# A graph network kernel: setup phase and node phase merged into one

**Trace summary.** How to read it: one execution, slowest core, us unless ns; L and a number is a source line. 1 busy time by engine, 2 the same in 40 slices (tenths; PEclk the granted TensorE clock), 3 DMA queues, 4 the chain that set the end, 5 groups by cost and what they waited for, 6 DMA issues and landing times. The chain is left out here.

```text
span 2807.4 us, 47067 instructions
## 1 busy us (share of the span) xinstructions
PE 2320.0 (83%) x9899; PEld 1825.9 (65%) x9900; DVE 1798.2 (64%) x2968; ACT 1123.0 (40%) x2375; POOL 1410.9 (50%) x1634
## 2 busy tenths in 40 slices
PE   1997777777777778772599999989999975999998
PEld 0555555545555455551388888867888865888887
DVE  7566777777677777777899999973444447222222
ACT  0213322323222222221588888753545430333332
POOL 2006777777777777772255555440000001677776
PEclk9998777788778887776699999999999987999999
DMA  6228999999999999990599999735111110344444
GB/s 145 87 95 289 339 337 343 337 338 340 338 338 336 339 340 338 342 337 27 163 294 295 293 296 295 255 94 175 52 49 52 49 43 16 60 71 71 71 71 60
DMA packets 449490, 576.36 MB, mean 205 GB/s; under 512 B 47634, under 2 KB 382820, under 8 KB 449334
## 3 DMA queue, kind: packets, MB, share of 16 engines
q0 software_dynamic: 90928, 258.36, 30.8%
q1 hardware_dynamic: 248440, 208.62, 23.7%
q10 hardware_dynamic: 110094, 109.07, 11.1%
HBM read 425.17 MB, written 150.71 MB: 205 GB/s over the span
## 5 line engine op out<-in xcount | busy, mean ns | idle before, releaser
L556 POOL DMA_INDIRECT x_or_keys<-kv_table,k_stage x832 | 790.0, 949 | 259.5 <-issue 226.3
L707 PE MATMUL q_ps<-r,onehotT 128*128 x1664 | 572.5, 504 | 102.7 <-ACT onehotT L636 101.2
L707 PEld LDWEIGHTS q_ps<-r,onehotT 128*128 128x128 f32 x1664 | 399.0, 252 | 188.7 <-issue 120.3
L1013 PE MATMUL sum_ps<-x_or_keys 128*128 128x264 f32 x1984 | 444.2, 388 | 20.3 <-DVE x_or_keys L966 20.3
L1013 PEld LDWEIGHTS sum_ps<-x_or_keys 128*128 128x128 f32 x1984 | 378.6, 191 | 85.7 <-DVE x_or_keys L966 20.5
L575 DVE TENSOR_TENSOR x_or_keys<-x_or_keys,ep_ps 128x1024 f32<-128x1024 f32 x208 | 253.4, 1218 | 243.6 <-DMA x_or_keys<-kv_table,k_stage 237.1
L642 ACT COPY k_stage<-src 128x4 int32 x204 | 39.4, 193 | 710.0 <-DVE x_or_keys L575 702.7
L966 DVE TENSOR_TENSOR x_or_keys<-x_or_keys 128x1024 f32<-128x1024 f32 x248 | 301.2, 1215 | 2.9 <-DMA x_or_keys<-v_by_step 2.9
L582 DVE TENSOR_TENSOR x_or_keys<-x_or_keys,q_ps 128x1024 f32<-128x1024 f32 x208 | 252.6, 1214 | 52.5 <-PE q_ps L707 52.1
L691 PE MATMUL ep_ps<-we,ef 128*128 128x64 f32 x832 | 158.3, 321 | 146.3 <-DVE x_or_keys L575 138.2
L933 ACT ACTIVATE far_v<-iota_row,place_v 128x128 bf16<-128x128 f32 x744 | 242.5, 388 | 60.6 <-POOL place_v L953 40.9
(11 more groups left out here) (271 smaller groups left out, 3103.7 us busy)
## 6 DMA issues: line engine op xcount, KB each, us to landing
x_or_keys<-v_by_step SPq DMA_DIRECT2D x248, 512.0 KB, 4.8
v_by_step<-x_or_keys ACTq DMA_DIRECT2D x208, 512.0 KB
ef<-in_ef_t SPq DMA_DIRECT2D x832, 32.0 KB
x_or_keys<-kv_table,k_stage POOLq DMA_INDIRECT x832
kv_table<-x_or_keys SPq DMA_DIRECT2D x50, 256.0 KB, 2.0
expert_w<-in_E POOLq DMA_DIRECT2D x2, 4096.0 KB, 22.9
x_or_keys<-in_x SPq DMA_DIRECT2D x1, 6400.0 KB, 27.3
xs_o<-in_x SPq DMA_DIRECT2D x25, 256.0 KB, 2.7
```

The lines of the kernel that those rows point to most:

```text
L556: nc.gpsimd.indirect_dma_start(out=k[:, p, s, :], out_offset=None, in_=a.kv_d, in_offset=bass.IndirectOffsetOnAxis(ap=stage[:, p, s:s + 1] ...
L707: last = nc.tensor.matmul(q_ps[p % 2][:, s * D:(s + 1) * D], onehotT[:, p % 2, s, :], g.q[:, bass.ds(win, 1), :].rearrange("p o d -> p (o ...
L1013: last = nc.tensor.matmul(sum_ps[r][:, 0:ACC], onehot[:, r, s, :], v[:, r, s, :], start=(s == 0), stop=(s == UNIT - 1))
```

**Old kernel.**

| | before |
|---|---|
| median of 3 runs | 2804.79 us (2804.07 to 2807.49) |
| profiled execution | 2809.2 us, span 2807.4 us |
| busy TensorE, VectorE | 83%, 64% of the span |
| busy ScalarE, GpSimd | 40%, 50% of the span |
| setup phase | 0 to 59.69 us |
| node phase | 59.69 to about 214 us |

**Task.**

```python
def _edge_attention(xn, edge_index, ef, ew, Wq, bq, Wk, bk, Wv, bv, We, be, Wo, bo):
    n = xn.shape[0]
    q = (xn @ Wq + bq).reshape(n, H, DH)
    k = (xn @ Wk + bk).reshape(n, H, DH)
    v = (xn @ Wv + bv).reshape(n, H, DH)
    src, dst = (edge_index[0], edge_index[1])
    ep = ef @ We + be
    scores = jnp.einsum('ehd,ehd->eh', q[dst], k[src] + ep[:, None, :]) * scale
    scores = scores * ew[:, None]
    ...
xn = _layernorm(x, ln1_g, ln1_b)        # x here is _layernorm(x) of the input
attn_out = _edge_attention(xn, ...)
x = x + alpha * attn_out
...
```

**Modification.** One function, `front_phase`, takes the place of both. x is loaded in four parts (windows 0 to 6, 7 to 13, 14 to 33, 34 to 49), with the weights between the second and the third. Statistics and norm are made for the first 14 windows, then the loop over the windows starts; on VectorE, ScalarE and TensorE it is partly unrolled, and the rest of the statistics, the late norm, the tables and the keys are placed between the windows. The norm's weights are applied by ScalarE and no longer by VectorE. Small transfers of the tables go from GpSimd's queue. The gathered ends of the edges lie in the buffer of the scores and no longer in that of q. One PSUM buffer, no longer two, takes the turned keys.

```diff
+def front_phase(nc, g, a):
+    FIRST = 14
+    PARTS = ((0, 7), (7, FIRST), (FIRST, 34), (34, WINDOWS))
+    COUNT_TRIP = 12
+    TURN_FROM = 40
...
         @block.sync
         def _(sp):
+            def load_x(n):
+                part = slice(*PARTS[n])
+                sp.dma_start(xs[:, part, :], x_w[:, part, :]).then_inc(x_in[n], 16)
+            load_x(0)
+            load_x(1)
...
+            sp.dma_start(wqkv[:], a.wqkv.rearrange("(c p) n -> p c n", p=P)).then_inc(w_in, 16)
+            sp.dma_start(bqkv[:], bcast(a.bqkv, [P, 3 * D])).then_inc(w_in, 16)
+            sp.dma_start(be[:], bcast(a.be, [P, DH])).then_inc(w_in, 16)
+            load_x(2)
+            load_x(3)
             sp.dma_start(last_i[:], bcast(a.last_dst, [P, EDGE_TILES])).then_inc(loaded, 16)
-            sp.dma_start(g.xs, a.x.rearrange("(w p) d -> p w d", p=P)).then_inc(x_in, 16)
...
         @block.vector
+            def take(w):
+                u = w % 2
+                dve.wait_ge(qkv_ready, w + 3)
+                nc.vector.tensor_tensor(g.q[:, w, :], qk_ps[u][:, 0:D], bqkv[:, 0:D], ALU.add)
+                if w >= 2:
+                    dve.wait_ge(kv_out[u], w // 2 * 16)
+                nc.vector.tensor_tensor(kv[:, u, 0:D], qk_ps[u][:, D:2 * D], bqkv[:, D:2 * D], ALU.add)
+                nc.vector.tensor_tensor(kv[:, u, D:2 * D], v_ps[u][:, 0:D], bqkv[:, 2 * D:3 * D],
+                                        ALU.add).then_inc(qkv_taken, 1)
...
+            stats_of(*PARTS[0])
+            stats_of(*PARTS[1])
+            variance_of(early)
+            first_norm(early, 1)
+            second_norm(early, 2)
             dve.wait_ge(w_in, 80)
...
+            for w in range(WINDOWS):
+                take(w)
+                if w < 4:
+                    stats_of(FIRST + 5 * w, FIRST + 5 * w + 5)
+                elif w < 8:
+                    stats_of(18 + 4 * w, 22 + 4 * w)
+                elif w == 8:
+                    variance_of(late)
+                elif w == 9:
+                    first_norm(late, 3)
+                elif w == 10:
+                    second_norm(late, 4)
+                elif w == 11:
+                    exits()
+                elif 12 <= w < 12 + SCOLS:
+                    tiles_below(w - 12)
+                elif w == 19:
+                    tiles_and_windows()
+                elif w == 20:
+                    steps_of_windows(0, 4)
+                elif w == 21:
+                    steps_of_windows(4, SCOLS)
+                elif w == 26:
+                    groups_of_windows()
+                elif w == 27:
+                    group_offsets()
+                elif w in (28, 29):
+                    groups_in(w - 28)
+                elif w == 30:
+                    group_tables()
+                elif w == 32:
+                    places_of_edges(0, 4)
+                elif w == 33:
+                    places_of_edges(4, SCOLS)
+                elif w == 34:
+                    edges_of_window()
+                elif w == 35:
+                    keys_of_edges()
+                elif w == 36:
+                    sources_of_edges()
+                elif TURN_FROM <= w < TURN_FROM + SCOLS:
+                    take_turned(w - TURN_FROM)
...
         @block.scalar
+            def gain(w, u):
+                act.wait_ge(xn_turned, w + 3)
+                act.wait_ge(qkv_ready, w + 1)
+                for c in range(KC):
+                    last = nc.scalar.activation(xT[:, u, c, :], tp[u][:, c * P:(c + 1) * P], ACT.Identity,
+                                                bias=b1[:, c:c + 1], scale=g1[:, c:c + 1])
+                last.then_inc(xT_ready, 1)
+            def steps(first, end):
+                with act.Fori(first // 2, end // 2) as i:
+                    for u in range(2):
+                        w = i * 2 + u
+                        gain(w + 1, 1 - u)
                         norm(w + 2, u)
...
         @block.tensor
+            def turn_edges(c):
+                pe.wait_ge(laid, 3)
+                if c >= 1:
+                    pe.wait_ge(evac, c)
+                for n, rows in enumerate((key_g, srcf_g, ew_g)):
+                    nc.tensor.transpose(tp_s[:, n * P:(n + 1) * P], rows[:, c, :], g.ident[:]).then_inc(turned, 1)
...
             turn(0, 0)
+            trips(0, COUNT_TRIP)
+            pe.wait_ge(counted, 1)
+            nc.tensor.matmul(count_ps[:, 0:TABLE_WINDOWS], ones_p[:], each, start=True, stop=True).then_inc(counts_in, 1)
+            trips(COUNT_TRIP, TURN_FROM // 2)
+            for w in range(TURN_FROM, WINDOWS):
+                if w + 1 < WINDOWS:
+                    turn(w + 1, (w + 1) % 2)
+                project(w, w % 2)
+                if w < TURN_FROM + SCOLS:
+                    turn_edges(w - TURN_FROM)
```

More of the change, by code:

```diff
@@ L266, in scales @@
                                    ALU.mult, ALU.mult).then_inc(mv_ready, 1)
-def node_phase(nc, g, a):
-    HALF = WINDOWS // 2
+def front_phase(nc, g, a):
[3 more added lines that the diff above has]
+    TURN_FROM = 40
     with ExitStack() as ctx:
         t = Tools(nc, ctx)
+        SPAN = SCOLS * P
+        places = g.scores[:, 0:STEPS, :].rearrange("p s h -> p (s h)")
+        ends_g = places[:, 0:2 * SPAN].bitcast(i32).rearrange("p (c e) -> p c e", c=SCOLS)
+        ew_g, srcf_g, key_g = (places[:, (2 + n) * SPAN:(3 + n) * SPAN].rearrange("p (c e) -> p c e", c=SCOLS)
+                               for n in range(3))
+        exit_step, below = (places[:, 5 * SPAN + n * EDGE_TILES:5 * SPAN + (n + 1) * EDGE_TILES] for n in range(2))
+        dst_g, src_g = ends_g[:, :, 0:P], ends_g[:, :, P:2 * P]
+        last_i, iota_tile = t.sb("last_i", [P, EDGE_TILES], i32), t.sb("iota_tile", [P, EDGE_TILES])
+        iota_p, iota_step = t.sb("iota_p", [P, 1]), t.sb("iota_step", [P, SCOLS])
+        tile_f, win_f, win_base = t.sb("tile_f", [P, SCOLS]), t.sb("win_f", [P, SCOLS]), t.sb("win_base", [P, SCOLS])
+        tile_i, win_i = t.sb("tile_i", [P, SCOLS], i32), t.sb("win_i", [P, SCOLS], i32)
+        relb_g = t.sb("relb_g", [P, SCOLS, P], bf16)
+        windows = t.sb("windows", [P, 8, TABLE_WINDOWS])
+        windows_i = t.sb("windows_i", [P, TABLE_WINDOWS], i32)
+        counts, last_group, offset, total = (windows[:, n, :] for n in range(4))
+        scratch, each, ones_w = windows[:, 4, :], windows[:, 5, :], windows[:, 6, :]
+        ones_p = t.sb("ones_p", [P, P])
+        no_rows = t.sb("no_rows", [P, 2, D])
+        of_group, base_f = t.sb("of_group", [P, GCOLS]), t.sb("base_f", [P, GCOLS])
+        of_group_i, base_i = t.sb("of_group_i", [P, GCOLS], i32), t.sb("base_i", [P, GCOLS], i32)
         xs, st = g.xs, g.st
@@ L285, in node_phase @@
         v_ps = [t.ps(f"v_ps{u}", [P, 512]) for u in range(2)]
-        w_in, chain = t.sem("na_w_in"), t.sem("na_chain")
+        counted, counts_in, grouped = t.sem("su_counted"), t.sem("su_counts"), t.sem("su_grouped")
+        loaded, consts, chain = t.sem("su_loaded"), t.sem("su_consts"), t.sem("su_chain")
+        gathered, rows_out, rows_in = t.sem("su_gathered"), t.sem("su_rows_out"), t.sem("su_rows_in")
+        tiles_known, laid, turned, evac = t.sem("su_tiles"), t.sem("su_laid"), t.sem("su_turned"), t.sem("su_evac")
+        x_in = [t.sem(f"su_x_in{n}") for n in range(len(PARTS))]
+        stats, w_in = t.sem("su_stats"), t.sem("na_w_in")
         var_ready, root_ready, mv_ready = t.sem("na_var"), t.sem("na_root"), t.sem("na_mv")
-        xn_ready = t.sem("na_xn")
-        xn_turned, xT_ready, qkv_taken = t.sem("na_turned"), t.sem("na_xT"), t.sem("na_taken")
-        qkv_ready, zeroed = t.sem("na_qkv"), t.sem("na_zeroed")
+        xn_ready, xn_turned, xT_ready = t.sem("na_xn"), t.sem("na_turned"), t.sem("na_xT")
+        qkv_taken, qkv_ready = t.sem("na_taken"), t.sem("na_qkv")
         kv_out = [t.sem("na_kv_out0"), t.sem("na_kv_out1")]
@@ L309, in _ @@
             for u in range(2):
[L310 removed]
+                sp.wait_ge(kv_out[u], 16 * (WINDOWS // 2))
         @block.gpsimd
         def _(pool):
[L315 to L316 removed]
+            nc.gpsimd.iota(g.iota_row[:], [[1, P]], base=0, channel_multiplier=0,
+                           allow_small_or_imprecise_dtypes=True).then_inc(consts, 1)
+            nc.gpsimd.iota(iota_p[:], [[0, 1]], base=0, channel_multiplier=1,
+                           allow_small_or_imprecise_dtypes=True).then_inc(consts, 1)
@@ new lines, in _ @@
+            nc.gpsimd.iota(iota_tile[:], [[1, EDGE_TILES]], base=0, channel_multiplier=0,
+                           allow_small_or_imprecise_dtypes=True).then_inc(consts, 1)
+            nc.gpsimd.iota(iota_step[:], [[P, SCOLS]], base=0, channel_multiplier=1,
+                           allow_small_or_imprecise_dtypes=True).then_inc(consts, 1)
+            nc.gpsimd.memset(g.ones[:], 1.0).then_inc(consts, 1)
+            nc.gpsimd.memset(ones_p[:], 1.0).then_inc(consts, 1)
+            nc.gpsimd.memset(ones_w, 1.0).then_inc(consts, 1)
@@ new lines, in _ @@
```

(235 more changed lines are left out.)

200 lines of the change are left out of this document (16 added, 184 removed).

**Outcome.** Run time went down by 1.3%.

The changed kernel takes 2768.93 us (2766.76 to 2770.79, 4 runs) against 2805.09 us, 36.2 us less. The ratio is 0.987, with a 95% interval of 0.9853 to 0.9887. The time lies 0.07 us inside the upper end of the forecast range (2769 us), 10 us above the forecast of 2759 us.

What follows compares the result with a forecast made beforehand. The prediction took TensorE to bound the node loop, which could start earlier: 49 - 4 - 1 gives 44 to 46 us off 2804.8 us. It forecast 2759 us, in the range 2750 to 2769 us.

Steps and rivals of the forecast that it cites:

- The loop starts 49 us earlier: Start of the node loop: first transpose near 18 us, not 67.16 us, once 14 windows of x are there; 49 us gained.
- 21 more transposes cost 4 us at most: In the TensorE-bound node loop: 21 transposes of the keys, at 0.19 us each, give back 4 us at most.
- VectorE hides the setup work between the blocks, so the loop stays at 2.80 us a block; waits cost perhaps 1 us: Node loop: VectorE, 7.5 us of every 20 idle, hides about 45 us of setup; late norm and x waits perhaps 1 us.
- It would end slower, 2808 us or more, if TensorE waited over 0.9 us on each block: Node loop: late VectorE work keeps TensorE waiting for free buffers on each of 50 blocks; 2808 us or more, chance 0.02.
- all that was given back: Node loop's losses against the earlier start: 4 us at most for key transposes and perhaps 1 us of waits.

**Why the prediction was right about the gain and 10 us too high on it.**

The main cause of the 36.2 us is that TensorE's node loop, which bounds this part, starts at 15.55 us and not at 67.16 us. With x loaded whole again the first transpose came at 30.41 us and the kernel took 2783.0 us, 14.1 us more than as changed for 14.8 us of start: an earlier start of the loop goes through to the end for the most part. So the parts of x account for 14.8 us of the 51.6 us. The other 36.8 us are read off the traces and were not tried one by one: 14.0 us of keys and 11.8 us of statistics of 36 windows that now stand between the blocks, 8.1 us by which x as one transfer landed earlier than before, 2.9 us of a shorter norm's chain and of weights that no longer arrive late.

- *The loop starts 49 us earlier.* Right in mechanism, 51.6 us in size. The second part of x landed at 8.6 us and not near 10 us (6400 KB in 28.1 us are 4.4 us for each 1000 KB, not the 4.3 us that were written, and even so 1792 KB would be there near 9 us). The norm's chain with 14 columns took 3.8 us and not 4.5 us, and the first transpose followed 0.7 us after it, with the weights in time. The prediction names tables among what stood ahead of the loop; they were ready before x, for which VectorE waited 4.87 us, and took nothing of the start.
- *21 more transposes cost 4 us at most.* A block with three of them took 3.12 us in place of 2.80 us, so the seven blocks cost 2.3 us.
- *VectorE hides the setup work between the blocks, so the loop stays at 2.80 us a block; waits cost perhaps 1 us.* The first half held: from 20 to 100 us every window of 20 us shows TensorE full. It held only with the norm's weights on ScalarE: with them back on VectorE the kernel took 2777.9 us, 9.0 us more. The second half is the step that failed. Two gaps cost 11.5 us, and no engine's load makes them. The forecast looked at the engines' room and not at the DMA engines: it took no account of the small table stores, which now run while the loop stores k and v. Beside two rows of 896 numbers, stored in element order, a k and v store takes up to 10.2 us to land, and beside three rows of 256 numbers up to 11.0 us, where it takes 2.0 us. The same 7 KB added in a quiet part of the loop made a third gap when stored in element order, and none with the 7 numbers of a partition together. A buffer of k and v is needed again after two blocks, so VectorE waits 5.4 and 5.5 us and TensorE 3.7 and 3.9 us. With five buffers in place of two the same stores came as late, nobody waited, and the kernel took 2757.6 us.
- *It would end slower, 2808 us or more, if TensorE waited over 0.9 us on each block.* The waits came, for a reason that was not named, and only in two places. The sum was off as well: 0.9 us on 50 blocks are 45 us, which put on 2759 us give 2804 us.

The sum closes: 51.6 us earlier, less 11.5 us for the gaps, 2.3 us for the transposes, 1.0 us for slower first two blocks (6.96 and 3.02 us, before 6.15 and 2.80 us) and 0.2 us for the count's matmul, is 36.6 us, against 36.2 us measured. The forecast of 44 to 46 us had 5 us for all that was given back, and it was 15.0 us.

Without the gaps the forecast would have been near: the run with five buffers lies at 2757.6 us, 1.4 us under the forecast. That is closer than its terms were, as the start was forecast 2.6 us too late and the transposes 1.7 us too dear, 4.3 us together. That the changed kernel's own time still lies in the range, by 0.07 us where its runs lie 4 us apart, is luck: the range had no room for a step that costs 11.5 us.

Each gap also costs at TensorE's clock. TensorE stood idle for 3.72 us, and in the 4 us around its restart the granted clock is 0.57 (0.50, the level of 1.2 GHz, from 109 to 111 us). Four matmuls of 128x512 that take 1.88 us at a granted clock of 1.00, the level of 2.4 GHz, take 3.68 us, so 1.8 of the 5.7 us of that gap are clock and not waiting. The two windows of the changed kernel with the restarts; columns: window, length, then PE, PEld, DVE, ACT and POOL busy, granted clock, DMA share, GB/s:

```profile
108.00:112.00 4.00, 3.77 (x6) 1.73 (x7) 2.89 (x14) 0.00 (x0) 1.05 (x2) 0.57 0.36 133
...
128.00:132.00 4.00, 3.89 (x7) 1.95 (x8) 2.44 (x7) 0.00 (x0) 1.63 (x3) 0.59 0.17 66
```

**What to carry to other kernels.**

When work is moved into a loop that is bound elsewhere, count its transfers as well as its engine time, and above all the pieces that they fall into: storing 7 KB in pieces of 4 bytes brought a DMA share of 0.94 for 11 us and a gap in the loop, 7 KB in pieces of 28 bytes left no trace. The number of pieces alone doesn't give the delay: 768 of them, in the second gap, held up a store as long as 1792 did in the first, and what sets it was not tried. A loop that had two buffers for its stores had them for the landing time of 2.0 us that it saw alone; ask what the longest landing will be once other traffic runs beside it, and give it as many buffers as that takes. And a serial stretch ahead of a bound loop is worth nearly its full length, here 14.1 us of the medians for 14.8 us, with runs of one kernel up to 7 us apart; count in it only what the chain to the loop waits for, since tables that are ready before x arrives cost nothing there.

**What the runs showed of the hardware that was not expected.**

- Stores on one queue delay those of another far beyond their bytes: beside 7 KB in element order on GpSimd's queue a 256 KB store on SyncE's queue took up to 10.2 us in place of 2.0 us, and beside 3 KB in element order up to 11.0 us. With 7 KB in element order added in a quiet part of the loop it took up to 9.7 us. The Trainium skill says in "DMA: Bandwidth & Descriptors", section "Queues, rings and completion order", that each DMA engine serves the queues it has work for by turns, a packet at a time; the trace fits a shared engine, though no run here tells turns from waiting behind the whole store.
- x as one transfer landed 20.4 us after its issue with little beside it, and 28.1 us after in the kernel before, where table stores in element order and gathers ran from 15.8 us on. Which of the two held it up was not tried.
